# A one-core decoder layer: the last two groups' pair lists are written between expert steps, and their outputs are summed by halves

## The edit

The pairs of groups 6 and 7 are no longer written in slots 141, 142, 157 and 158 but two at a time behind steps 17 to 20 and steps 41 to 44. The lists of the second part are read back behind step 46 and no longer before step 39. Groups 6 and 7 are loaded, summed, normalized and stored in four halves (two sequences each) by loops of their own behind all steps. The moments and scales of groups alternate between two sets of tiles.

```diff
-LIST_SLOTS = ((0, SLOTS), (1, ALL_SLOTS - 1))
+LIST_SLOT = SLOTS
 LIST_STEP = FIRST_BLOCK[1] - 6
+PAIR_STEPS = ((GROUPS - 2, 17), (GROUPS - 1, LIST_STEP - 8))
+LIST_LOAD_STEP = LIST_STEP - 3
-SUM_STEPS += [NB + 2 + 3 * k for k in range(GROUPS - PARTS[0][1])]
-ALL_STEPS = SUM_STEPS[-1] + 5
+ALL_STEPS = NB + 2
+TAIL = PARTS[0][1]
...
+            def load_half(g, h):
+                if g == TAIL and h == 0:
+                    for k in range(NV):
+                        sp.wait_ge(out_stored[k], out_stores(k, NB))
+                if h == 0:
+                    sp.wait_ge(y_stored[g % NY], 16 * (g // NY))
+                first = g * GT + h * GT // 2
+                for c in range(2):
+                    at_ = c * TOKENS + first
+                    sp.dma_start(sums(g)[c][:, half(h), :], pair_out[at_:at_ + GT // 2, :]
+                                 .rearrange("(s p) d -> p s d", p=P))\
+                        .then_inc(r_loaded[g % NR] if h == 0 else half_loaded[g % NR], 16)
+
+            def store_half(g, h):
+                sp.wait_ge(S["y_done"], GS * g + half(h).stop)
+                sp.dma_start(rows_of(out, g)[:, half(h), :], sums(g)[0][:, half(h), :])\
+                    .then_inc(y_stored[g % NY], 16)
...
-            for g in range(late, late + NR):
-                load_pairs(g)
...
-            for g in range(late, GROUPS):
-                store(g)
+            for g in range(TAIL, GROUPS):
+                for h in range(2):
+                    load_half(g, h)
+            for g in range(TAIL, GROUPS):
+                for h in range(2):
+                    store_half(g, h)
...
-            def list_pairs(j, c):
+            def list_pairs(j, first, n):
...
-                for s in range(GS):
-                    k = c * GS + s
+                for k in range(first, first + n):
+                    c, s = divmod(k, GS)
                     pool.indirect_dma_start(pair_table, bass.IndirectOffsetOnAxis(
                         ap=place_i[:, j % 2, k:k + 1], axis=0), pair[:, j % 2, c, s, :], None)\
                         .then_inc(pair_stored[j % 2], 16)
...
+            def half_scales(g, h):
+                mine = half(h)
+                base = 4 * half_at(g, h)
+                pool.wait_ge(S["e_mv_ready"], GS * g + mine.stop)
+                mv, rstd, shift = e_mv[g % 2][:, mine, :], e_rstd[g % 2][:, mine], e_shift[g % 2][:, mine]
+                root(pool, S["e_scale"], base, rstd, mv[:, :, 1], eps_all[:, mine], minus_half[:, mine])
+                norm_shift(pool, S["e_scale"], base + 2, shift, mv[:, :, 0], rstd, S["pool_passed"])
...
-                if k in (9, 10) and is_group(j - 1):
-                    list_pairs(j - 1, k - 9)
+                if k in (9, 10) and is_group(j - 1) and j - 1 < PAIR_STEPS[0][0]:
+                    list_pairs(j - 1, GS * (k - 9), GS)
...
                 for i in steps_after(n):
                     step(i)
+                    for j, first in PAIR_STEPS:
+                        if 0 <= i - first < GS:
+                            list_pairs(j, 2 * (i - first), 2)
+                    if i == LIST_LOAD_STEP:
+                        load_lists(1)
...
+            def half_norm(g, h):
+                act.wait_ge(S["e_scale"], 4 * half_at(g, h) + 4)
+                r = sums(g)[0]
+                for s in range(GS)[half(h)]:
+                    act.activation(r[:, s, :], r[:, s, :], ACT.Identity, bias=e_shift[g % 2][:, s:s + 1],
+                                   scale=e_rstd[g % 2][:, s:s + 1]).then_inc(S["y_done"], 1)
...
-                if g:
-                    dve.wait_ge(S["y_done"], GS * g)
+                if g >= 2:
+                    dve.wait_ge(S["y_done"], GS * (g - 1))
...
+            def sum_half(g, h):
+                r = sums(g)
+                done = 2 * half_at(g, h)
+                mine = range(GS)[half(h)]
+                if h == 0:
+                    dve.wait_ge(r_loaded[g % NR], 48 * (g // NR + 1))
+                else:
+                    dve.wait_ge(half_loaded[g % NR], 32)
+                dve.tensor_tensor(r[0][:, half(h), :], r[0][:, half(h), :], r[1][:, half(h), :], ALU.add)\
+                    .then_inc(S["sum_step"], 1)
+                dve.wait_ge(S["sum_step"], done + 1)
+                dve.tensor_tensor(r[0][:, half(h), :], r[0][:, half(h), :], r[2][:, half(h), :], ALU.add)\
+                    .then_inc(S["sum_step"], 1)
...
```

More of the change, by code:

```diff
@@ L115, in sums_at, with half_at @@
 def sums_at(i, piece):
-    return [g for g in range(GROUPS) if SUM_STEPS[g] + piece == i]
+    return [g for g in range(TAIL) if SUM_STEPS[g] + piece == i]
+def half_at(g, h):
+    return TAIL + 2 * (g - TAIL) + h
 def stand_apart(eng, passed):
@@ L315, in layers @@
         e_stats = sb("e_stats", [P, GS, 6])
-        e_mv = sb("e_mv", [P, GS, 2])
-        e_rstd = sb("e_rstd", [P, GS])
-        e_shift = sb("e_shift", [P, GS])
+        e_mv = [sb(f"e_mv{k}", [P, GS, 2]) for k in range(2)]
+        e_rstd = [sb(f"e_rstd{k}", [P, GS]) for k in range(2)]
+        e_shift = [sb(f"e_shift{k}", [P, GS]) for k in range(2)]
         def x_buf(i):
@@ L364, in layers, with half @@
         other_sums = [[grid(early, (NY + 2 * k + c) * GS * DM, GS, DM) for c in range(2)] for k in range(NR)]
+        def half(h):
+            return slice(h * GS // 2, (h + 1) * GS // 2)
         def sums(g):
@@ L414, in layers @@
         out_stored = [sem(f"out_stored{k}") for k in range(NV)]
+        half_loaded = [sem(f"half_loaded{k}") for k in range(NR)]
         r_loaded = [sem(f"r_loaded{k}") for k in range(NR)]
@@ L600, in store @@
                 sp.dma_start(rows_of(out, g), sums(g)[0]).then_inc(y_stored[g % NY], 16)
-            late = PARTS[1][0]
-            for g in range(late + NR):
+            for g in range(GROUPS):
                 load_y2(g)
-                if g < late:
+                if g < TAIL:
                     load_pairs(g)
@@ L608, in _ @@
                     store(g - NR)
-            for g in range(late, late + NR):
-                load_pairs(g)
-            for g in range(late + NR, GROUPS):
-                load_y2(g)
-                load_pairs(g)
-            for g in range(late, GROUPS):
-                store(g)
+            for g in range(TAIL, GROUPS):
[4 more added lines that the diff above has]
+                    store_half(g, h)
             for k in range(NY):
-                sp.wait_ge(y_stored[k], 16 * len(range(k, GROUPS, NY)))
+                sp.wait_ge(y_stored[k], 16 * sum(1 + (g >= TAIL) for g in range(k, GROUPS, NY)))
         @block.gpsimd
@@ L726, in layer_scales @@
                 norm_shift(pool, S["l_scale"], 4 * j + 2, l_shift[:], l_mv[:, :, 0], l_rstd[:], S["pool_passed"])
-            def list_pairs(j, c):
-                if c == 0:
+            def list_pairs(j, first, n):
+                if first == 0:
                     pool.wait_ge(S["place_i_ready"], j + 1)
@@ L789, in output_scales @@
                 pool.wait_ge(S["e_mv_ready"], GS * (g + 1))
-                root(pool, S["e_scale"], 4 * g, e_rstd[:], e_mv[:, :, 1], eps_all[:], minus_half[:])
-                norm_shift(pool, S["e_scale"], 4 * g + 2, e_shift[:], e_mv[:, :, 0], e_rstd[:], S["pool_passed"])
+                mv, rstd, shift = e_mv[g % 2], e_rstd[g % 2], e_shift[g % 2]
+                root(pool, S["e_scale"], 4 * g, rstd[:], mv[:, :, 1], eps_all[:], minus_half[:])
+                norm_shift(pool, S["e_scale"], 4 * g + 2, shift[:], mv[:, :, 0], rstd[:], S["pool_passed"])
+            def half_scales(g, h):
[5 more added lines that the diff above has]
+                norm_shift(pool, S["e_scale"], base + 2, shift, mv[:, :, 0], rstd, S["pool_passed"])
             def slot(n):
@@ L822, in _ @@
                 slot(n)
-                for p, m in LIST_SLOTS:
-                    if n == m:
-                        load_lists(p)
+                if n == LIST_SLOT:
+                    load_lists(0)
                 for e, m in EXPERT_SLOTS:
@@ L830, in _ @@
                     step(i)
+                    for j, first in PAIR_STEPS:
[3 more added lines that the diff above has]
+                        load_lists(1)
                     for g in sums_at(i, 3):
                         output_scales(g)
+            for g in range(TAIL, GROUPS):
+                for h in range(2):
+                    half_scales(g, h)
         @block.scalar
@@ L1034, in output_norm @@
                 for s in range(GS):
-                    act.activation(r[:, s, :], r[:, s, :], ACT.Identity, bias=e_shift[:, s:s + 1],
-                                   scale=e_rstd[:, s:s + 1]).then_inc(S["y_done"], 1)
+                    act.activation(r[:, s, :], r[:, s, :], ACT.Identity, bias=e_shift[g % 2][:, s:s + 1],
[4 more added lines that the diff above has]
+                for s in range(GS)[half(h)]:
+                    act.activation(r[:, s, :], r[:, s, :], ACT.Identity, bias=e_shift[g % 2][:, s:s + 1],
```

(23 more changed lines are left out.)

## The program it belongs to

```python
x = _layernorm(x + attn(x, wq, wkv, wo, bo))             # 32 sequences x 128 tokens x 256, 16 heads, causal
x = _layernorm(x + mlstm(x, ctx, ctx, gates, ln_weight)) # 4 heads of 64, gated, no state between sequences
def ffn(flat):                                           # 4096 tokens, 8 experts, 2 chosen per token
    logits = flat @ router_weight.T + router_bias
    topk_vals, topk_idx = jax.lax.top_k(softmax(logits), 2)
    gu = jnp.einsum('th,ehf->tef', flat, gate_up_proj) + gate_up_bias
    gate = jnp.minimum(gu[..., :I], LIMIT)
    up = jnp.clip(gu[..., I:], -LIMIT, LIMIT)
    act = (up + 1.0) * gate * jax.nn.sigmoid(gate * ALPHA)
    down = jnp.einsum('tei,eih->teh', act, down_proj) + down_bias
    return jnp.einsum('te,teh->th', w, down)             # w: the two chosen scores, else 0
x = _layernorm(x + ffn(x))
```

## Where the time went without the edit

| | before |
|---|---|
| median of 3 runs | 1172.12 us (1166.09 to 1175.78) |
| the profiled execution | 1172.84 us, its span 1170.8 us |
| busy: PE, DVE, ACT, POOL | 86%, 70%, 56%, 43% |
| mean granted clock of PE | 0.941 of full |
| PE busy, 977 to 1005 us | 12.13 of 28.00 us, granted clock 0.72 |
| PE busy, 1005 to 1055 us | 48.17 of 50.00 us, granted clock 0.95 |
| six steps, by the starts of POOL's stores at 1037.49 and 1055.80 us | 18.31 us, 3.05 us each |
| last block's store landed; first loads of the last two groups issued | 1145.0 us; 1145.1 us |
| DMA rate, 1055 to 1142 us and 1142 to 1171 us | 204 and 131 GB/s |

### Profiler output for the unedited kernel

One profiled execution on the slowest core, in us unless ns is written; L12 is line 12 of the kernel. 1 busy time (PEld: TensorE's weight loads), 2 busy tenths in 40 slices (PEclk: granted clock), 3 DMA queues, 4 the chain that ended last, 5 costly groups with the idle time before them and its releaser, 6 DMA issues.

```text
span 1170.8 us, 24166 instructions
## 1 busy us (share of the span) xinstructions
PE 1008.7 (86%) x7400; PEld 826.9 (71%) x7400; DVE 824.0 (70%) x3265; ACT 655.1 (56%) x2251; POOL 505.6 (43%) x640
## 2 busy tenths in 40 slices
PE   5999999999899999989999989865988895898870
PEld 3788887777787777777778777653776774687650
DVE  7667667768668777876876786784676756578772
ACT  2566765676576666667667667632633342343542
POOL 6300102513440650461343165356658855566762
PEclk9999999999899999999999999877898987899995
DMA  6001101120310311212021013121322123226664
GB/s 197 13 9 34 35 10 37 46 74 11 55 55 11 65 38 55 53 31 73 11 56 55 20 44 102 65 61 42 96 82 64 62 92 55 74 82 216 205 191 130
DMA packets 74275, 79.19 MB, mean 68 GB/s; under 512 B 23772, under 2 KB 62849, under 8 KB 74154
## 3 DMA queue, kind: packets, MB, share of 16 engines
q1 hardware_dynamic: 64458, 57.06, 17.0%
q0 software_dynamic: 9696, 20.61, 5.9%
HBM read 58.62 MB, written 19.02 MB: 66 GB/s over the span
## 4 chain that ended last, share of the span: by engine, by line
PE 51%; DVE 18%; POOL 13%; ACT 8%; issue 6%; DMA 3%; another core or an unknown queue 1%; DVEq 0%; ACTq 0%; POOLq 0%; SPq 0%
PE proj_bank L1672 11%; PE proj_bank L1684 5%; PE acc L1724 5%; PE prob_bank L1736 4%; PE score_bank L1698 4%; PE prob_bank L1708 4%; PE acc L1909 4%; POOL pair_table L737 2%; ACT big L868 2%; POOL pair_out L779 2%; DVE big L1161 2%; POOL big L774 2%; DMA big<-y_rows,token_of 1%; PE proj_bank L1934 1%; DVE big L1137 1%
## 5 line engine op out<-in xcount | busy, mean ns | idle before, releaser
L1672 PE MATMUL proj_bank<-wx 128*128 128x512 f32 x768 | 214.3, 415 | 15.0 <-ACT big L854 10.8
L868 ACT ACTIVATE big<-big,neg_max 128x128 f32<-128x128 f32 x512 | 198.5, 392 | 26.2 <-DVE neg_max L1141 25.9
L1672 PEld LDWEIGHTS proj_bank<-wx 128*128 128x128 f32 x768 | 136.0, 190 | 54.6 <-ACT big L854 14.6
L847 ACT ACTIVATE big<-proj_bank 128x512 f32<-128x512 f32 x128 | 76.2, 595 | 149.8 <-PE proj_bank L1672 148.7
L705 POOL TENSOR_SCALAR_AFFINE_SELECT early<-early 128x512 f32<-128x512 f32 x32 | 22.4, 698 | 283.4 <-ACT early L904 283.2
L1161 DVE COPY big<-prob_bank 128x512 f32<-128x512 f32 x128 | 88.0, 688 | 55.4 <-PE prob_bank L1708 51.6
L1137 DVE CUSTOM_DVE_ANT_0 big<-score_bank,mask 128x128 f32<-128x128 f32 x512 | 117.6, 284 | 3.6 <-remote 2.1
L1684 PE MATMUL proj_bank<-wx 128*128 128x256 f32 x726 | 112.2, 291 | 3.0 <-ACT big L847 3.0
L779 POOL DMA_INDIRECT pair_out<-big,output_of x78 | 81.8, 1048 | 67.2 <-ACT big L1018 58.1
L1708 PE MATMUL prob_bank<-ident,big 128*128 128x128 f32 x512 | 80.9, 282 | 25.2 <-DVE oT_lo L1097 23.6
L1684 PEld LDWEIGHTS proj_bank<-wx 128*128 128x128 f32 x726 | 95.4, 191 | 9.1 <-ACT big L847 3.4
(11 more groups left out here) (278 smaller groups left out, 2359.3 us busy)
## 6 DMA issues: line engine op xcount, KB each, us to landing
early<-maxima SPq DMA_DIRECT2D x32, 256.0 KB
early<-pair_out SPq DMA_DIRECT2D x16, 512.0 KB, 6.3
big<-in_x_dram SPq DMA_DIRECT2D x8, 512.0 KB
x_res<-in_x_dram SPq DMA_DIRECT2D x8, 512.0 KB, 3.4
x_res<-in_ctx_dram SPq DMA_DIRECT2D x8, 512.0 KB, 3.4
early<-in_ctx_dram SPq DMA_DIRECT2D x32, 128.0 KB, 2.8
y_rows<-early SPq DMA_DIRECT2D x8, 512.0 KB, 3.3
early<-y_rows SPq DMA_DIRECT2D x8, 512.0 KB, 5.4
```

The lines of the kernel that those rows point to most:

```text
L868: act.activation(probs[:, k, h, :], probs[:, k, h, :], ACT.Exp, bias=neg_max[:, k, h:h + 1], scale=ATT_SCALE, accum_out=row_sum[:, k, h:h ...
L1672: last = pe.matmul(proj_bank[:], w[q][:, c, col:col + P], xT_[:, c, :], start=(k == 0), stop=(k == 3 * KC - 1))
```

## Timing with the edit

Faster: a run takes 0.83% less time than it did.

Over 20 runs of each the changed kernel took 1163.12 us (1156.95 to 1169.22) and the kernel before 1173.2 us (1166.09 to 1177.08): the ratio is 0.9917, 95% interval 0.9901 to 0.9933, a gain of 0.8%. The profiled execution has a span of 1161.4 us (before: 1170.8) and a mean granted clock of 0.948 (before: 0.941).

The account below looks back on a forecast made before the run. The prediction took PE as the limit in steady expert steps, 3.05 us a step, and POOL around the last slot. From 1172 us it took 11 (group 7), 1 (group 6) and 4 (tail): 1156 us, range 1146 to 1168.

Parts of the forecast that it names:

- group 6's writes: Moving group 6's pair writes: nothing changes in POOL's work, 1 us gained for a wait that goes.
- the term of 11 us: Around the last slot, spreading group 7's eight pair writes: the middle loses 8 us in place of 19, 11 us gained.
- PE's two waits: Around the last slot before the change, PE runs out of fetched rows twice, 10.69 and 5.12 us, 15.8 us together.
- the low clock behind them: PE's clock is 0.72 in the stretch around the last slot, estimated to lose 3 us more.
- The estimate for what stays: Around the last slot after the change, 8 us still lost: 5 us of POOL's delay not absorbed, 3 us more possible.
- the fetches' lead: Fetches go out three steps before PE needs them, about 9 us; 3 us are transfer, 6 us absorb POOL's delay.
- slow landing: The spread pair writes' own slow landing, with PE's wait for the lists in step 49, may add 3 us.
- rest of the landing: Behind step 46, POOL still waits 1.3 us for pair writes to land: 6.43 less two steps' issues of about 5.1.
- The tail: Behind the last steps, halves in place of whole groups 6 and 7, on the path that sets the end: 4 us gained.
- the first sum's shorter wait for its loads: In the tail, the first sum by halves need not wait for a full group's loads; part of the 4 us.
- group 7's moments no longer waiting 2.30 us for group 6's normalization: In the tail, this 2.30 us wait goes; part of the 4 us.
- a smaller last store: In the tail, the last normalization (2.07 us) and store are half as large; part of the 4 us.

## Looking back

### Why the prediction was right in direction and range, and where it missed

**The measured outcome.** The change takes 1173.2 us to 1163.12 us, ratio 0.9917. Three parts make it up: spreading group 7's eight pair writes over four expert steps and reading the lists later wins 7.7 us; summing the last two groups by halves wins 3.8 us; moving group 6's eight pair writes loses 3.7 us. Some 1.6 us of the difference of the two spans stand in the other stages, 1.1 of them between the writes of blocks 54 and 77, and aren't explained. The main cause is group 7's move: with it alone undone the kernel took 1170.31 us, 1.0011 of the time before in the same series.

**The total.** 1156 us was predicted, 1146 to 1168 as range; 1163.12 was measured. The direction held, and the gain of 16 us was 10 us. The shortfall lies in two terms: group 6's writes, 1 us of gain forecast and 3.7 us of loss measured, and group 7's, 11 us forecast and 7.7 us measured.

**Group 7's writes: the mechanism was right, the size too large.** The forecast was that eight writes at 1.28 us and a wait of 6.43 us made POOL fetch too late, that this lost 19 us, and that 8 us would still be lost. With the writes left out the stage of 24 steps between the output writes of blocks 30 and 54 took 80.20 us, against 97.34 us before and 89.68 us after, so the loss was 17.1 us and is 9.5 us: the term of 11 us measured 7.7. Of the loss before, 15.8 us were PE's two waits and 3 us were estimated for the low clock behind them; PE took 5.4 and 5.5 us for the steps behind these waits (991.10 to 996.51 and 1004.68 to 1010.22 us) in place of 3.05, 4.9 us more than usual, and still the loss was under 19 us. A part of the waits would probably have been there anyway: PE waits 1.55 us for DVE at this place in the changed kernel.

The estimate for what stays was made of 5 us from the sum of POOL's issues less the fetches' lead, and 3 us for slow landing. With 8 rows in place of 128 in each of group 7's writes the stage took 87.04 us, so with 8 rows each they cost 6.8 us, nearly all of it issues, and the other rows add 2.6 us. The lead was priced with a landing of 3 us, so that 6 of its 9 us would absorb POOL's delay. Among the writes of 128 rows the two fetches for which PE waited were used 6.8 and 5.0 us behind their issue, among those of 8 rows 2.8 and 3.5 us. What remained was thus priced 1.5 us too low, and what was lost before 1.9 us too high.

The issues did set the pace while the pairs were written: the output writes of blocks 39 to 43 stand 5.1 us apart in the trace after, 5.0 us when the pair writes carried only 8 rows, and 3.05 us without them. The Trainium skill, "Perfetto Trace Analysis", section "Summary: the profiler window per engine type", says that the profiled window of a DMA issued from GpSimd ends with the making of its descriptors and hides the movement of the data. The trace agrees: the last pair write before the change took 0.96 us on POOL (991.72 to 992.68), and POOL then stood 6.43 us until it could read (999.10).

**The wait for the landing was no cost.** The forecast put 1.3 us of rest of the landing on the path. POOL waited 3.01 us, and with the read one step later, so that it didn't wait, the stage took 90.34 us in place of 89.68. Nor did PE wait for the lists in step 49 beyond the 1.17 us that it also waits with no pair write at all.

**Group 6's writes: this step failed.** It was "moving group 6's writes changes nothing in POOL's work; I give it 1 us for a wait that goes". The work is indeed the same, eight issues of 1.28 us. What changed is what they stand beside. Before, four of them ran at 874.20 us and the other four one step later, in a time in which POOL would in part have been idle: in the changed kernel it stands there for 5.82 us until ACT delivers the next block (880.20 us), in the kernel before its longest wait there is 1.71 us. Some 4 us of the 10.2 us were hidden in this way. Behind steps 17 to 20 they stand between POOL's work on the heads of group 7 and its fetches, in a stretch in which the chain of waits runs through POOL, and the four steps that hold them took 9.8 us more. With these writes put back alone the stage between the output writes of blocks 12 and 30 took 86.45 us in place of 90.02, and the kernel 1156.8 us where the kernel before took 1168.88 us in the same series, ratio 0.9896 in place of 0.9917. The forecast, 1156 us of 1172 us, is a ratio of 0.986, so this step alone doesn't make up the miss.

**The tail was right in size, and in two of its three reasons.** 4 us were predicted, by the first sum's shorter wait for its loads, by group 7's moments no longer waiting 2.30 us for group 6's normalization, and by a smaller last store. The span from the last block's write to the end went from 28.29 to 24.52 us, and with the tail alone left whole the ratio was 0.9949 in place of 0.9917. The smaller last store shows no gain: from the end of the last normalization to the end it took 4.4 us in both. The loads gave 2.1 us of it (first sum 4.0 us behind the loads' issue, not 6.1), the chain from the first sum to the last normalization 1.7 us (13.5 us, not 15.1).

### What to carry to other kernels

Before work is moved on an in-order engine, look at where that engine stands idle within a step or two of the old place and of the new one: the same eight issues were partly hidden in a wait of 5.82 us and cost 3.6 us more outside it, though their own busy time is the same. A burst of DMA issues on the engine that also prefetches is priced by how far the prefetch runs ahead, with the landing time that a fetch has among these DMAs (5.0 and 6.8 us here) and not the one that it has alone (2.8 us). Spread over four steps, group 7's burst cost 9.5 us in place of 17.1, since each step still took the 5.1 us of its four issues. Test the parts of a change apart when they act at different places, and cut the span at an event that every step has: the stage of group 6's move repeats within 0.4 us over the kernels that share it, where a kernel's totals scatter by several us.

### What the runs showed of the hardware

- POOL's price of an indirect DMA hardly depends on its rows: 128 rows of 8 bytes cost 0.96 us and a gap of 0.30 us, 8 rows 0.86 to 0.91 us in seven of eight writes (1.05 us in the other) and the same gap.
- Fetches land later among such writes. In the kernel before, the fetch issued at 1001.91 us was used by PE at 1004.68 us, 2.8 us later, and the one issued at 984.07 us behind four pair writes not until 991.10 us, 7.0 us, with PE waiting for it all the while. In the changed kernel a fetch between pair writes of 128 rows took 6.8 us (997.64 to 1004.43 us); with 8 rows in each write it took 2.8 us (998.30 to 1001.09 us). The Trainium skill, "DMA: Bandwidth & Descriptors", section "Specifications", gives 512 bytes as the least transfer for full rate and a read-modify-write below it. That pair rows of 8 bytes are slow for this reason no run here shows.
- A wait of PE costs more than its length. Behind the wait of 3.16 us (to 1004.43 us) the granted clock was 0.66 between 1005 and 1010 us, down to the lower of the two levels (1.2 GHz) for part of it, and PE took 5.1 us from the turn of block 47's rows to that of block 48's in place of 3.05.
